# Layer 3's feed-forward: the order of scores and last norms, shifted tokens from PSUM, folded LayerNorm scale and shift, ten more filler matmuls

## What was changed

Queries and keys: the loop over the groups ends one step earlier on every engine; the last group's sum of squares is put behind the first `scores` on TensorE, its inverse norm behind the first exponentials on ScalarE, and the scaling of the last two groups behind the first two maxima on VectorE. Shifted tokens are written straight from PSUM plus residual, ahead of the residual's own update. LayerNorm's scale is multiplied into `wa` and `wg` and its shift added to `ba` and `bgl` once, in the prologue. Ten more filler matmuls (`LATE`) run behind the reciprocal standard deviation. Two accumulators change banks.

```diff
+LATE = 10
...
+                    def norm(v):
+                        if v == 1 and l:
+                            pe.wait_ge(s.layer_done, l)
+                        if v >= 2:
+                            pe.wait_ge(s.norm_taken, l * P + v - 1)
+                        for half in range(2):
+                            pe.wait_ge(s.squared, u0 + 2 * v + half + 1)
+                            last = nc.tensor.matmul(PB[:, 4 + v % 2, :], c.bd32, b.SQ[:, v % 2, half, :], start=half == 0, stop=half == 1)
+                        last.then_inc(s.norm_ready, 1)
+
+                    for i in range(P):
...
                             scores(m)
+                            if m == 0:
+                                norm(P - 1)
...
-                        pe.wait_ge(s.ctx_copied, l * NT + t + 1)
-                        last = nc.tensor.matmul(PB[:, 2, :], w.o[:, t * 128:(t + 1) * 128], b.OF[:, t, :], start=t == 0, stop=t == NT - 1)
+                        pe.wait_ge(s.ctx_copied, l * NT + max(t + 1, NT - 1))
+                        last = nc.tensor.matmul(PB[:, 4, :], w.o[:, t * 128:(t + 1) * 128], b.OF[:, t, :], start=t == 0, stop=t == NT - 1)
                     last.then_inc(s.o_ready, 1)
                     pe.wait_ge(s.shift_done, 2 * l + 2)
                     ln_tensor(nc, pe, s, c, hs, PB, l)
                     keep_warm(nc, c, PB)
+                    pe.wait_ge(s.ln_rstd, 2 * l + 2)
+                    keep_warm(nc, c, PB, LATE)
                     pe.wait_ge(s.hn_ready, l + 1)
...
+                    def inverse(v):
+                        act.wait_ge(s.norm_ready, l * P + v + 1)
+                        nc.scalar.activation(b.NR[:, v % 2, :], PB[:, 4 + v % 2, :], ACT.Relu, bias=c.normlow).then_inc(s.norm_taken, 1)
+                        act.wait_ge(s.norm_taken, l * P + v + 1)
+                        link(nc.scalar.activation(b.NR[:, v % 2, :], b.NR[:, v % 2, :], ACT.Ln, scale=NORM_SCALE, bias=c.normhigh))
+                        if v >= 2:
+                            act.wait_ge(s.both_ready, l * P + v - 1)
+                        nc.scalar.activation(b.RN[:, v % 2, :], b.NR[:, v % 2, :], ACT.Exp, scale=-0.5, bias=c.lnnorm).then_inc(s.rnorm_ready, 1)
+
+                    for i in range(P):
...
                             last.then_inc(s.win_exped, 1)
+                        if m == 0:
+                            inverse(P - 1)
...
-                    shift()
-                    dve.wait_ge(s.shift_done, 2 * l + 1)
-                    seq = lambda x: x.rearrange("p (s t) -> p s t", t=SEQ)
-                    for i in range(P + 1):
+                    if l == 0:
+                        shift()
+                        dve.wait_ge(s.shift_done, 1)
+                    def normalised(v):
+                        dve.wait_ge(s.first_turned, l * P + v + 1)
+                        dve.wait_ge(s.rnorm_ready, l * P + v + 1)
+                        dve.wait_ge(s.second_turned, l * P + v + 1)
+                        nc.vector.tensor_tensor(b.QK[:, 2 * v:2 * v + 2, :], b.CS[:, v % 2, 0:3:2, :], b.RN[:, v % 2, :].unsqueeze(1).broadcast_to([128, 2, T]),
+                                                ALU.mult).then_inc(s.both_ready, 1)
+
+                    for i in range(P):
...
+                        if i == 1 or i == 2:
+                            normalised(i - 1)
...
                             dve.wait_ge(s.win_max, a0 + m + 1)
+                            if m < 2:
+                                normalised(P - 2 + m)
...
-                    link(nc.vector.tensor_tensor(F[:], F[:], PB[:, 2, :], ALU.add))
-                    shift()
+                    now, before = (lambda x: seq(x[0:64, :])), (lambda x: seq(x[64:128, :])[:, :, 0:SEQ - 1])
+                    nc.vector.tensor_tensor(b.HS[0:64, :, :], now(F), now(PB[:, 4, :]), ALU.add)
+                    nc.vector.tensor_tensor(b.HS[64:128, :, 1:SEQ], before(F), before(PB[:, 4, :]), ALU.add).then_inc(s.shift_done, 1)
                     dve.wait_ge(s.shift_done, 2 * l + 2)
-                    link(ln_vector(nc, dve, s, c, b.HN[:], PB, link, l))
-                    nc.vector.tensor_scalar(b.HN[:], b.HN[:], w.lg, w.lb, ALU.mult, ALU.add).then_inc(s.hn_ready, 1)
+                    link(nc.vector.tensor_tensor(F[:], F[:], PB[:, 4, :], ALU.add))
+                    ln_vector(nc, dve, s, c, b.HN[:], PB, link, l).then_inc(s.hn_ready, 1)
...
+                    if l < DEPTH - 1:
+                        nc.vector.scalar_tensor_tensor(out=b.HS[0:64, :, :], in0=now(PB[:, 5, :]), scalar=w.b2[0:64], in1=now(F), op0=ALU.add, op1=ALU.add)
+                        nc.vector.scalar_tensor_tensor(out=b.HS[64:128, :, 1:SEQ], in0=before(PB[:, 5, :]), scalar=w.b2[64:128], in1=before(F),
+                                                       op0=ALU.add, op1=ALU.add).then_inc(s.shift_done, 1)
+                        dve.wait_ge(s.shift_done, 2 * l + 3)
...
+                        for l in range(DEPTH):
+                            for i, (f0, fn) in enumerate(FT):
+                                nc.tensor.matmul(PB[0:fn, 1, 6 * l + i:6 * l + i + 1], ws[l].wa[:, f0:f0 + fn], ws[l].lb, start=True, stop=True)
+                                last = nc.tensor.matmul(PB[0:fn, 1, 6 * l + 3 + i:6 * l + 4 + i], ws[l].wg[:, f0:f0 + fn], ws[l].lb, start=True, stop=True)
+                        last.then_inc(s.shifts_ready, 1)
...
+                        dve.wait_ge(s.shifts_ready, 1)
+                        for l in range(DEPTH):
+                            for i, (f0, fn) in enumerate(FT):
+                                nc.vector.tensor_tensor(ws[l].ba[0:fn, i:i + 1], ws[l].ba[0:fn, i:i + 1], PB[0:fn, 1, 6 * l + i:6 * l + i + 1], ALU.add)
+                                nc.vector.tensor_tensor(ws[l].bgl[0:fn, i:i + 1], ws[l].bgl[0:fn, i:i + 1], PB[0:fn, 1, 6 * l + 3 + i:6 * l + 4 + i], ALU.add)
+                            nc.vector.tensor_scalar(ws[l].wa, ws[l].wa, ws[l].lg, None, ALU.mult)
+                            nc.vector.tensor_scalar(ws[l].wg, ws[l].wg, ws[l].lg, None, ALU.mult)
```

More of the change, by code:

```diff
@@ L1608, in _ @@
                         if i:
[L1609 to L1615, removed]
+                            norm(i - 1)
                     def scores(m):
@@ L1683, in _ @@
                         pe.wait_ge(s.hid_ready, 3 * l + i + 1)
-                        last = nc.tensor.matmul(PB[:, 0, :], w.w2[0:fn, i * 128:(i + 1) * 128], b.HH[0:fn, i, :], start=i == 0, stop=i == 2)
+                        last = nc.tensor.matmul(PB[:, 5, :], w.w2[0:fn, i * 128:(i + 1) * 128], b.HH[0:fn, i, :], start=i == 0, stop=i == 2)
                     last.then_inc(s.out_ready, 1)
@@ L1709, in _ @@
                         if i:
[L1710 to L1717, removed]
+                            inverse(i - 1)
                     for m in range(A + 4):
@@ L1752, in _ @@
                 two = lambda x: x.unsqueeze(1).broadcast_to([128, NB, SEQ])
+                seq = lambda x: x.rearrange("p (s t) -> p s t", t=SEQ)
                 for l in range(DEPTH):
                     w, u0, a0 = ws[l], l * U, l * A
-                    shift()
-                    dve.wait_ge(s.shift_done, 2 * l + 1)
-                    seq = lambda x: x.rearrange("p (s t) -> p s t", t=SEQ)
-                    for i in range(P + 1):
+                    if l == 0:
[8 more added lines that the diff above has]
+                    for i in range(P):
                         if i < P:
@@ L1806, in _ @@
                     dve.wait_ge(s.out_ready, l + 1)
+                    if l < DEPTH - 1:
[3 more added lines that the diff above has]
+                        dve.wait_ge(s.shift_done, 2 * l + 3)
                     dst = F if l < DEPTH - 1 else c.Y
-                    nc.vector.scalar_tensor_tensor(out=dst[:], in0=PB[:, 0, :], scalar=w.b2, in1=F[:],
+                    nc.vector.scalar_tensor_tensor(out=dst[:], in0=PB[:, 5, :], scalar=w.b2, in1=F[:],
                                                    op0=ALU.add, op1=ALU.add).then_inc(s.layer_done, 1)
@@ L1888, in network @@
             with ExitStack() as pro:
-                s = semaphores(nc, pro, "x_loaded loaded exped folded fold_ready dve_link pool_link")
+                s = semaphores(nc, pro, "x_loaded loaded exped folded shifts_ready fold_ready dve_link pool_link")
                 with nc.Block() as block:
```

## The computation

```python
def _layer(x, wqkv, qs, ksc, wo, lg, lb, w1, b1, w2, b2):   # DEPTH = 2 of these
    h = shift_token(x)            # the second half of the features is taken one token earlier
    q, k, v = jnp.split(h @ wqkv, 3, axis=-1)               # 8 heads of 64
    q = l2norm(q) * qs
    k = l2norm(k) * ksc
    q, k = rotary_xpos(q, k)
    o = local_attention(q, k, v)  # windows of 64, each sees itself and the window before
    x = x + o @ wo
    h = shift_token(x)
    mu = h.mean(-1, keepdims=True)
    var = h.var(-1, keepdims=True)
    h = (h - mu) / jnp.sqrt(var + 1e-05) * lg + lb
    h = h @ w1 + b1
    a, g = jnp.split(h, 2, axis=-1)
    h = a * jax.nn.gelu(g, approximate=False)
    return x + h @ w2 + b2
```

## Where the time went without the edit

| | |
|---|---|
| median of 3 runs | 4293.75 us |
| the profiled execution: its time, its span | 4289.45 us, 4287.8 us |
| busy, share of the span | PE 73%, PEld 40%, DVE 56%, ACT 41%, POOL 28% |
| mean granted TensorE clock | 0.811 |
| the loop over layer 3, one chunk (3762 to 4017 us) | PE 188.44, DVE 146.93, ACT 108.31, POOL 90.15 us busy of 255 |

### Profiler output for the unedited kernel

The page is one execution under the profiler, slowest core; times in us unless marked ns, Lnnn a source line. Parts: engine busy times, 40 slices in busy tenths (PEclk is TensorE's granted clock), DMA queues, the critical chain, the costliest instruction groups (busy, mean ns, idle before and its releaser), DMA issues. The chain is left out here.

```text
span 4287.8 us, 54316 instructions
## 1 busy us (share of the span) xinstructions
PE 3135.6 (73%) x20266; PEld 1705.2 (40%) x20266; DVE 2390.9 (56%) x3405; ACT 1757.2 (41%) x3556; POOL 1207.0 (28%) x878
## 2 busy tenths in 40 slices
PE   6888888888234888887677676776777768678687
PEld 3444444444121444433344343443434434334343
DVE  3444444344373777887665555565555655555555
ACT  2333333333223556655334344253443534435344
POOL 0000000000341445555353331442413424233242
PEclk9888888888556999998879788597886977868779
DMA  2000000000221333322200000000000000000001
GB/s 94 8 7 7 5 7 2 7 7 8 89 79 33 82 87 92 91 80 72 75 1 6 8 6 8 1 6 8 6 6 3 6 8 3 6 6 6 8 1 8
DMA packets 82171, 112.05 MB, mean 26 GB/s; under 512 B 9920, under 2 KB 47296, under 8 KB 81344
## 3 DMA queue, kind: packets, MB, share of 16 engines
q1 hardware_dynamic: 76608, 98.31, 7.7%
q0 software_dynamic: 5376, 11.02, 1.1%
HBM read 82.55 MB, written 26.74 MB: 25 GB/s over the span
## 5 line engine op out<-in xcount | busy, mean ns | idle before, releaser
L369 ACT ACTIVATE l_PT<-PB 128x512 f32<-128x512 f32 x512 | 277.9, 595 | 551.1 <-PE PB L280 551.1
L280 PE MATMUL PB<-l_QM,l_KP 32*128 32x256 f32 x2048 | 378.3, 500 | 131.9 <-DVE l_QM L418 76.1
L1411 POOL TENSOR_TENSOR l_ST<-l_ST,l_CT 128x1024 f32<-128x1024 f32 x128 | 316.4, 2472 | 354.6 <-DVE l_ST L1350 354.6
L407 DVE TENSOR_REDUCE keep_MXP<-PB 128x4 f32<-128x1024 f32 x256 | 301.5, 1220 | 108.2 <-PE PB L253 108.2
L1350 DVE TENSOR_TENSOR_SCAN l_ST<-l_DA,l_DB 128x1024 f32<-128x1024 f32 x128 | 357.5, 2793 | 4.4
L280 PEld LDWEIGHTS PB<-l_QM,l_KP 32*128 32x128 f32 x2048 | 243.9, 245 | 257.2 <-ACT l_PT L369 99.6
L1562 POOL TENSOR_TENSOR l_PT<-l_PT,l_PEN 128x512 f32<-128x512 f32 x168 | 212.9, 1287 | 206.0 <-ACT l_PT L369 206.0
L703 POOL MEMSET l_KV<- 128x4 f32 x8 | 0.8, 104 | 923.2 <-POOLq L109 923.2
L1344 DVE TENSOR_TENSOR l_DB<-PB,l_BT 128x1024 f32<-128x1024 f32 x128 | 155.2, 1213 | 136.2 <-PE PB L1110 136.2
L1273 ACT ACTIVATE l_DA<-PB,keep_aneg 128x510 f32<-128x510 f32 x256 | 161.0, 683 | 163.2 <-DVE l_ST L1350 88.6
L1731 ACT ACTIVATE l3f_PP<-PB,l3f_MN 128x128 f32<-128x128 f32 x512 | 144.2, 371 | 186.4 <-DVE l3f_MN L1787 186.4
(11 more groups left out here) (408 smaller groups left out, 6797.5 us busy)
## 6 DMA issues: line engine op xcount, KB each, us to landing
l_WB<-in_w2f_dram SPq DMA_DIRECT2D x80, 320.0 KB, 3.0
l_WB<-in_w2f_dram SPq DMA_DIRECT2D x80, 258.0 KB, 2.7
l_XR<-xs_mid SPq DMA_DIRECT2D x80, 64.0 KB, 1.8
ys_mid<-l_YO SPq DMA_DIRECT2D x80, 64.0 KB, 2.8
s_mid<-keep_S SPq DMA_DIRECT2D x17, 256.0 KB, 2.0
w3fs<-in_w3f_dram SPq DMA_DIRECT2D x1, 3127.0 KB, 18.2
keep_XI<-in_x_dram SPq DMA_DIRECT2D x9, 256.0 KB, 3.0
x_mid<-keep_X SPq DMA_DIRECT2D x9, 256.0 KB, 3.0
```

Of the source, the lines that this page charges most:

```text
L280: last = nc.tensor.matmul(PB[:, 4 + u % STBANKS, kt * SEQ:(kt + 1) * SEQ], b.KP[rows, a, i, k0:k0 + 128], b.QM[rows, n % 2, :], start=True ...
L369: nc.scalar.activation(b.PT[:, u % PSLOTS].rearrange("p k q -> p (k q)"), PB[:, 4 + u % STBANKS, :], ACT.Exp).then_inc(s.exp_done, 1)
L407: nc.vector.tensor_reduce(dst[:, 2 * pair:2 * pair + 2, :, 16 + n % 2], PB[:, 2 * pair:2 * pair + 2, :].rearrange("p r (t k) -> p r t k", ...
L1411: nc.gpsimd.tensor_tensor(b.ST[:, g % RING], b.ST[:, g % RING], b.CT[:, k % 2, :].unsqueeze(1).broadcast_to([128, 2, T]), ALU.mult).then_i ...
```

## On the chip

Run time went down by 1.6%.

The changed kernel took 4215.57 us (median of 4 runs, 4202.13 to 4234.82) against 4286.63 us for the kernel before in the same runs: a ratio of 0.9843, 95% interval 0.9808 to 0.9878, so 1.2 to 1.9% faster. The execution that was profiled took 4234.82 us, the slowest of the four; its span was 4233.2 us.

The account below looks back on a forecast made before the run. No engine is full; the chain of waits between DVE, ACT, POOL and PE, 16 times over, counts. 3.8 us a layer times 16 is 61, less about 6 for the prologue: net 55 us, so 4238 us, range 4205 to 4270.

Parts of the forecast that it names:

- The score order: Start of local scores: maximum moves 4.7 us, last scaling ends near 3963.4, first sum begins 1.4 us a layer earlier.
- The fillers: Gate and value matmuls: ten warming matmuls fill PE's idle time ahead of the normalised tile and recover 1.5 us a layer.
- The tail: Layer's end: scale-and-shift instruction leaves the path, 0.6 us; shifted copies become two additions from PSUM, saving about 0.3 us.
- The prologue: Before the layers: 24 narrow passes at 0.23 us or more and their additions cost about 6 us.
- The way to slower: Half-clock warming matmuls end some 1.4 us behind the normalised tile, scores' second pair loses its gain: about 4310 us.

## Looking back

### Why the prediction held, and which of its steps did not

The main cause of the gain is the new score order: alone it took the kernel before to 4228.81 us, 0.9868 of it, and taken out of the changed kernel it cost 40 us (4255.43 against 4215.57 us). The late filler matmuls come second: alone 0.9919. The two overlap, so 55 and 32 us don't add up: the change as a whole gave 71 us by the medians (4286.63 to 4215.57), 67 us by the ratio. The order acts in two ways. The first sum starts 0.95 us a layer earlier, 15 us in all. And TensorE meets its lower clock less in the scores: from a layer's first sum to its output projection the mean granted clock was 0.839 to 0.877 in four traces with the old order and 0.918 to 0.953 in four with the new.

- **The time.** The forecast was 4238 us, in a range of 4205 to 4270, and a gain of more than 1%; the kernel took 4215.57 us. The gain of 55 us was sized too small by 16 us against the medians.
- **The score order was forecast to start the first sum 1.4 us a layer earlier, 22 us in all.** This term was mis-sized both ways: the first sum gained less, the order as a whole more. Where the projection runs alike (second layers of the kernel before, profiled again, and of the order alone) the first maximum comes 4.84 us earlier, after 20.41 instead of 25.25 us, but the first sum only 0.95 us earlier, after 26.47 instead of 27.42 us. From maximum to sum 5.5 us were forecast and 6.05 came. The chain is the one forecast: the maximum, its multiplication by -8, ScalarE's exponentials and last inverse norm, the last scaling. But that small multiplication now stands where GpSimd still works on the last group, and takes 0.73 us instead of 0.17. Timeline of the kernel before, VectorE:

```profile
3963.36 0.17 DVE L1787 TENSOR_SCALAR l3f_MN<-l3f_MX 128x4 f32<-128x4 f32 x1
```

Timeline of the changed kernel, GpSimd (POOL), VectorE and ScalarE (ACT):

```profile
3913.00 1.26 POOL L1859 TENSOR_TENSOR l3f_CS<-l3f_CS 128x512 f32<-128x512 f32 x1 [1.77 <-DVE l3f_CS L1789]
...
3913.55 0.73 DVE L1805 TENSOR_SCALAR l3f_MN<-l3f_MX 128x4 f32<-128x4 f32 x1
...
3916.82 0.72 ACT L1713 ACTIVATE l3f_RN<-l3f_NR,consts 128x512 f32<-128x512 f32 x1
...
3917.74 1.23 DVE L1777 TENSOR_TENSOR l3f_QK<-l3f_CS,l3f_RN 128x1024 f32<-128x1024 f32 x1 [0.37 <-ACT l3f_RN L1713]
```

In all 64 layers traced with the new order it takes 0.73 or 0.74 us and ends 0.02 to 0.03 us behind GpSimd's subtraction; in the 64 with the old order it takes 0.17 us and no GpSimd instruction runs beside it. That the one waits for the other is read from these ends; no run moved GpSimd's work away. The last scaling starts 0.20 us behind the inverse norm, so the first scaling, 2.25 us beside GpSimd's addition where the last one takes 1.23, is not what delays the sum.

The worth of the order is nevertheless 40 to 55 us, 2.5 to 3.4 us a layer. What the forecast lacked goes along with TensorE's clock, which the prediction gave to the fillers only. With the order alone the stretch from the first gate matmul to the end of the last output matmul (the gate stretch) took 8.93 us a layer with no filler added, against 9.71 and 10.29 in two profiles of the kernel before; as these two differ by 0.58 us themselves, the size of that effect is uncertain. With the old order put back into the changed kernel the gate kept its clock (7.94 us), but from the first to the last sum a layer took 17.63 us instead of 16.65.

- **The fillers were forecast to bring back 1.5 us a layer, 24 us.** As a mechanism this was right: alone they brought 32 us by the medians and 99.4 us of gate and value matmuls, and in all four kernels that have them the mean gate stretch is 7.94 to 7.99 us. What the prediction lacked is that this gain isn't theirs alone: without them the order and the tail already reach 8.38 us in the profiled execution, while the times without them spread from 4217.65 us at a clock of 0.830 to 4270.03 us at 0.818. The Trainium skill, page "TensorE: Matmul & The Clock Gate", section "HAM oscillation — how this bites in real kernels", tells that long enough idle gaps between bursts of matmuls drop the clock and the next burst starts at half rate; the traces agree only in part. In eleven of the 16 layers of the first profile before, the first passes come 0.85 us apart behind 3.2 us of idle time, but in the other five 0.43 us apart behind the same 3.2 us; in the changed kernel they come 0.43 us apart behind at most 0.43 us.
- **The tail (scale and shift folded, shifted tokens written from PSUM) was forecast to save 0.6 us at the normalised tile and 0.3 us at the shifted tokens.** In the changed kernel's second layers, away from the gathers, the stretch from the LayerNorm's first matmul to the gate went from 7.20 to 6.62 us, and that from the end of the output projection to the LayerNorm from 1.67 to 1.47 us: 0.58 and 0.20 us. The prologue was forecast to cost 6 us and cost 5.0. With the tail put back alone the kernel took 4223.62 us; 8 us more by the medians, which the intervals (0.9816 to 0.9870 and 0.9808 to 0.9878) don't tell apart. Its trace shows a part that the forecast left out: with the old tail all eight second layers take 17.3 us from the first to the last sum, with the new one 15.9 us in seven of eight, and in six of eight without the late fillers. Those faster layers have no lower clock in that stretch.
- **The way to slower**, fillers at half clock that end 1.4 us behind the normalised tile, did not come: in the layer shown all 18 fillers took 4.05 us and ended 0.4 us ahead of it.

What stays open is why the order changes the clock at the gate, some 32 us behind the softmax transposes: the idle time just ahead of the gate, 47.6 us in 16 layers with the order alone, lies between those of the two profiles of the kernel before (50.8 and 43.0 us). Shown is that TensorE's idle time of 5.5 us ahead of these transposes shrinks to 2.4 us, and that full clock is found more often behind both places. The fillers brought 22 us on top of the other parts by the medians, but the one trace without them shows only 0.4 us a layer in the gate stretch. That trace is of the second fastest of seven runs, and the two longest had the lower clock (0.818 against 0.830); neither was traced, so where they lost it is not shown.

### What to carry to other kernels

When an engine is held back by a tile that only the second half of the next stage needs, start the next stage ahead of it; but count the gain at the first instruction behind both, here the sum (0.95 us), not at the one that moved most, the maximum (4.84 us). If TensorE waits in the middle of such a stage, price its idle holes as well, since the matmuls behind a hole may run at half clock, and two edits that fill holes don't add up. Look also at what runs beside an instruction that moves: here a multiplication of 128x4 elements went from 0.17 to 0.73 us beside GpSimd, and it stood on the path. Profile the unchanged kernel twice before a difference in one stretch is put down to the change.

### What the hardware showed that was not expected

- The same program takes different clock levels in the same layers from one execution to the next. In the first profile of the kernel before seven of eight first layers took 10.8 to 10.9 us from the first gate matmul to the end of the last output matmul, and the second layers 8.0, 9.5 or 11.0; in its second profile it was 9.7 us in all first layers and 10.9 us in all second ones.
- Around GpSimd's indirect gathers in each chunk's first layer, work came up to 1 us late, in one profile of the kernel before and not in the other (4.4 against 3.7 us in the output projection). That the gathers cause it is not shown. One chunk took 147.4 us in the changed kernel's profile, where the other seven took 139.9 or 140.0, and one 150.7 us in the profile with the old tail (the others at most 143.9).
- A VectorE multiplication of two SBUF tiles took 1.23 us alone and 2.25 us beside POOL's additions. The Trainium skill, page "SBUF — State Buffer", section "Who interferes with whom", says that a VectorE instruction with two SBUF inputs contends with a GpSimd instruction that reads SBUF; this pair of rows agrees.
- The attention of layer 3, which the change does not touch, took 120.9 to 132.7 us a chunk in the first profile before and 119.5 to 123.0 in that after; that alone moves a whole execution by some 17 us (7 chunks at 124.3 and 121.8 us). The work ahead of layer 3 went the other way: its first projection began at 2224.9 us before and at 2242.8 us after, of which the prologue explains 5.0, and at 2214 to 2243 us over the eight traces. A gain of 10 or 20 us can't be read from the times of two single executions.
